# Identity made by GpSimd, a narrower load of constants and another order at the front of an attention and mixture-of-experts kernel

## The chip, the cores and the metric

The kernel runs on all eight cores of one Trainium2 chip, one launch, one sequence of the batch on each core; the cores exchange nothing. The metric is device time in microseconds (us) of the slowest core. Before the change the median of 3 runs is 134.35 us (133.38 to 134.5).

## The reference, cut to what matters

Each core computes, for its own sequence x (256 tokens of 128 channels), a layer norm, cross attention with 16 heads of 8 channels over a context of 256 tokens, a residual, a second layer norm, and a dense mixture of four experts (hidden size 2730), again with a residual.

```python
def layer(x, ctx, mask):
    x = x + attention(layernorm(x), ctx, ctx, mask)      # q from x; k, v from the context
    return x + experts(layernorm(x))

def attention(query, key, value, mask):
    q, k, v = proj(query, wq, bq), proj(key, wk, bk), proj(value, wv, bv)
    scores = where(mask == 0, -inf, q @ k.T / sqrt(8))
    return (softmax(scores) @ v) @ wo.T + bo
```

## The kernel before, in words

Each engine has a program of its own, written out by hand, and semaphores connect them. No scheduler moves anything: the order in the code is the order on the engine. The work falls into a front (loads, first layer norm, projections), eight attention units (two tiles of 128 queries by four groups of four heads), a transition (output projection, second layer norm), and 43 steps over the experts' weights.

The front is what the change touches. SyncE (SP, L251) issues all loads on one queue, in this order: x, the query and key weights, the context, the constants `cst` (182 columns: a 128x128 identity, then 54 columns of row masks, comparison tables and biases), the mask's first tile, the value weights, the mask's second tile, and so on. GpSimd (POOL, L317) fills constants and then takes the inverse deviations of x's two tiles (L328, a power). VectorE (DVE, L569) takes x's statistics, normalises both tiles (L535), copies the transposed tiles out of PSUM (`copy_xnT`, L558), and finishes each projection (`pack`, L545). ScalarE (ACT, L384) copies the query and key weights into a repeated layout (L391), waits for `cst`, and rounds each projection's low rows (`low_rows`, L400), which `pack` then uses. `by_head` (L246) spreads one group's queries over its four heads.

TensorE (PE, L842) begins with matmuls on constants (`keep_warm`, L839), which compute nothing that is used. Then come the projections in the order of the table `PROJ`. Its entries are (kind, group): kind 1 is the keys, from the context; kind 0 the queries, from the normalised and transposed x. Group 0's queries are projected for the first tile only, 128 columns; the second tile follows later (L864). `transpose_xn` (L834) turns a tile of x by a matmul with the identity. `PROJ` sets the order on PE, ACT and DVE alike.

The value matmuls (L856) wait for the value weights. The scores (L880), their row tops (L599 on DVE), the exponentials (L420 on ACT), transposes of the probabilities (L892) and the weighted values (L908) follow. The scores of groups 1 to 3 wait for `by_head` on POOL.

Of the kernel before, what the change touches and what calls it, by code (L numbers as in the profile page):

```python
# [13 lines left out]
P = 128  # L14
# [30 lines left out]
EPS = 1e-5  # L45


PROJ = [(1, 0), (1, 1), (0, 0), (0, 1), (1, 2), (0, 2), (1, 3), (0, 3)]
DIRECT = 2
FRONT_WARM, GAP_WARM, EARLY_WARM, TAIL_WARM = 22, 1, (2, 8), 8  # L50


C_ID, C_LO, C_HEAD, C_GE, C_GT, C_N = 0, P, P + 2, P + 6, P + 22, P + 38
C_BQK, C_ALL = C_N, C_N + 4 * G
# [25 lines left out]
def program(nc, x, ctxT, mask, wts, wo_heads, bv, bo, consts, wpair, wlast, biases, dbT, router, shares, out):  # L80
    ctx = ExitStack()
    with ctx:
        def sb(name, shape, dt=F32):
            return ctx.enter_context(nc.sbuf_tensor(name, shape, dt))

        def sem(name):
            return ctx.enter_context(nc.semaphore(name))


        cst = sb("cst", [P, C_ALL])  # L90
        ident = cst[:, C_ID:C_ID + P]
        w4 = sb("w4", [P, 4, P])
        wqk = sb("wqk", [P, 2, G, 4, 32])
        bqk_sb = cst[:, C_BQK:C_ALL].rearrange("p (a n g) -> p a n g", a=2, n=2)
# [8 lines left out]
        one = sb("one", [P, 1])  # L103
# [47 lines left out]
        xnT_bank, v_bank, warm_bank, idle_bank = bank[4], bank[3], bank[4], bank[1]  # L151
# [6 lines left out]
        def routing(at, *shape):  # L158
# [12 lines left out]
        s_x, s_cst, s_wqkv, s_wv, s_ctx = (sem("x_loaded"), sem("cst_loaded"), sem("wq_wk_loaded"),  # L171
                                            sem("wv_loaded"), sem("ctx_loaded"))
# [3 lines left out]
        s_pset = sem("pool_constants_made")  # L176
# [2 lines left out]
        s_proj, s_v, s_vaug = sem("qk_projected"), sem("v_projected"), sem("values_made")  # L179
        s_qkhi, s_pack = sem("qk_low_rows_rounded"), sem("qk_packed")  # L180
        s_late, s_late_lo, s_late_pack = sem("late_projected"), sem("late_low_rows_rounded"), sem("late_packed")
        s_rspread = sem("last_inverses_repeated")
        s_qhd, s_qhp = sem("qhead_made_vector"), sem("qhead_made_pool")
        s_mb, s_xb = sem("maskb_made"), sem("bias_added")
        s_sc, s_top, s_exp, s_pt = sem("scores_done"), sem("top_made"), sem("probs_made"), sem("probs_transposed")
# [49 lines left out]
        def packed(n, g):  # L235

            return PROJ.index((n, g)) + 1

# [13 lines left out]
        def _(sp):  # L252
            sp.dma_start(x0[:, :, :], x.rearrange("(p t) c -> p t c", t=QT)).then_inc(s_x, 16)
            sp.dma_start(w4[:, 0:2, :], wts[:, 0:2, :]).then_inc(s_wqkv, 16)
            sp.dma_start(ctx_sb[:, :], ctxT).then_inc(s_ctx, 16)
            sp.dma_start(cst[:, :], consts).then_inc(s_cst, 16)
            by_tile = mask.rearrange("(p t) k -> p t k", t=QT)
            sp.dma_start(mask_sb[:, 0, :], by_tile[:, 0, :]).then_inc(s_mask, 16)
            sp.dma_start(w4[:, 2:3, :], wts[:, 2:3, :]).then_inc(s_wv, 16)
# [57 lines left out]
        def _(pool):  # L317
            pool.memset(expo[:, :], -0.5).then_inc(s_pset, 1)
            pool.memset(one[:, :], 1.0).then_inc(s_pset, 1)
            pool.memset(vaug[:, :, :, DK:VW], 0.0).then_inc(s_pset, 1)  # L320
            pool.wait_ge(s_pset, 3)
            pool.memset(vaug[:, :, :, DK:DK + 1], 1.0).then_inc(s_pset, 1)
# [198 lines left out]
        def _(dve):  # L521
# [11 lines left out]
            def normalise(t, dst, src, m_v, r_s, inverted, made):  # L533
                dve.wait_ge(inverted, t + 1)
                dve.tensor_scalar(dst[:, t, :], src(t), m_v[:, t, 0:1], r_s[:, t:t + 1], ALU.subtract,  # L535
                                  ALU.mult).then_inc(made, 1)
# [4 lines left out]
            def pack(n, g):  # L541

                dve.wait_ge(s_qkhi, packed(n, g) if g < G - 1 else len(PROJ))
                w = width(n, g)
                dve.scalar_tensor_tensor(out=qkpack[:, g, n, 0:w], in0=proj_bank[n, g][:, 0:w],  # L545
                                         scalar=bqk_sb[:, 0, n, g:g + 1], in1=qkhi[:, g, n, 0:w].bitcast(F32),
                                         op0=ALU.add, op1=ALU.subtract).then_inc(s_pack, 1)
# [8 lines left out]
            def copy_xnT(t):  # L556
                dve.wait_ge(s_tx, t + 1)
                dve.tensor_copy(xnT[:, t * P:(t + 1) * P], xnT_bank[:, t * P:(t + 1) * P]).then_inc(s_xnT, 1)  # L558
# [16 lines left out]
            add_epsilon(1, mv, s_stat, s_var)  # L575
            for t in range(QT):
                normalise(t, xn, loaded_x, mv, rstd, s_rstd, s_xn)
            dve.wait_ge(s_cst, 16)
            copy_xnT(0)
            pack(*PROJ[0])  # L580
            copy_xnT(1)
            for n, g in PROJ[1:3]:
                pack(n, g)

            dve.wait_ge(s_pack, packed(0, 0))
            for j in range(0, HG, 2):
                by_head(dve, 0, j, j + 2, 0).then_inc(s_qhd, 1)
            pack(*PROJ[3])

            def tops(u):  # L590

# [234 lines left out]
        def _(pe):  # L826
            def project(n, g):
                moving, w = ctx_sb if n else xnT, width(n, g)
                pe.matmul(proj_bank[n, g][:, 0:w], wqk[:, n, g, :, :].rearrange("p q c -> p (q c)"), moving[:, 0:w],
                          start=True, stop=True).then_inc(s_proj, 1)  # L830

            def transpose_xn(t):
                pe.wait_ge(s_xn, t + 1)
                pe.transpose(xnT_bank[:, t * P:(t + 1) * P], xn[:, t, :], ident).then_inc(s_tx, 1)  # L834

            def keep_warm(count, dst):

                for _ in range(count):
                    pe.matmul(dst[:, 0:S], nc.const_aps.tensor(1.0, [P, P], BF16), nc.const_aps.tensor(1.0, [P, S], BF16),  # L839
                              start=True, stop=True)  # L840

            keep_warm(FRONT_WARM, warm_bank)  # L842
            pe.wait_ge(s_wqk, 1)
            pe.wait_ge(s_ctx, 16)
            project(*PROJ[0])
            pe.wait_ge(s_cst, 16)
            transpose_xn(0)
            project(*PROJ[1])
            keep_warm(GAP_WARM, idle_bank)
            pe.wait_ge(s_xnT, 1)  # L850
            transpose_xn(1)
            pe.wait_ge(s_wqk, 2)
            project(*PROJ[2])
            pe.wait_ge(s_wv, 16)
            for kt in range(QT):
# [301 lines left out]
```

## Time and profile before

| | |
|---|---|
| median of 3 runs | 134.35 us (133.38, 134.35, 134.5) |
| the profiled execution: device time | 133.6 us |
| its span on the slowest core (core 5) | 131.8 us; the other cores 130.6 to 130.9 |
| outside the span | 1.8 us |
| PE busy | 125.4 us, 95% of the span |
| ACT, DVE, POOL busy | 113.7, 99.2, 97.8 us |
| chain that ended last | PE 85%, DVE 5%, DMA 3%, SP's queue 2%, POOL 1%, issue 1% |
| granted clock of TensorE by the page | 0.9 or more of full speed in all 40 slices |

The span is the time from a core's first to its last instruction. The chain is followed back from the last instruction, at each step to what released it. Where a core is named below, the times are from that core's own start; the profile has all eight.

### The profile page before, as it was taken

To read this page: it belongs to the slowest core of one execution; us is meant where nothing else is said; L and a number is where in the kernel's file an instruction comes from. 1 tells how busy PE (TensorE), PEld (TensorE's weight loads), DVE (VectorE), ACT (ScalarE), POOL (GpSimd) and SP (SyncE) were. 2 spreads that over 40 slices of the span, in tenths; PEclk is the share of its full clock that TensorE was granted. 3 is DMA by queue.
4 is the path that set the end of the run, shared out by engine and by line. 5 is a ranking of instruction groups with operands and counts; after the bars stand their busy time and mean duration, and the time that the engine had idled before them with its cause. 6 is when DMAs were issued, how large, how long until landed. Compare 5 with 4: busy or idle time off the path is not lost.

```text
span 131.8 us, 3201 instructions; the slowest of 8 cores (130.6 to 131.8 us)
## 1 busy us (share of the span) xinstructions
PE 125.4 (95%) x1091; PEld 118.0 (90%) x1091; DVE 99.2 (75%) x276; ACT 113.7 (86%) x243; POOL 97.8 (74%) x72
## 2 busy tenths in 40 slices
PE   7998799999899999999999999999999999999980
PEld 5686688788699999999999999999999999999970
DVE  1489999997547997957685777678675797979950
ACT  4469999996589999999999999999999999999600
POOL 3348699992239999988889898989888898897000
PEclk9999999999999999999999999999999999999999
DMA  4749970433004677677889776668543888000001
GB/s 94 131 91 222 259 279 23 126 120 118 2 5 119 131 233 231 165 217 208 169 262 241 211 207 211 173 187 208 163 136 78 232 231 250 14 0 0 0 0 45
DMA packets 11645, 19.09 MB, mean 145 GB/s; under 512 B 2532, under 2 KB 6380, under 8 KB 11628
## 3 DMA queue, kind: packets, MB, share of 16 engines
q1 hardware_dynamic: 11628, 18.88, 52.5%
q8 instruction: 9, 0.15, 0.4%
q14 instruction: 8, 0.07, 0.2%
HBM read 18.74 MB, written 0.14 MB: 143 GB/s over the span
## 4 chain that ended last, share of the span: by engine, by line
PE 85%; DVE 5%; DMA 3%; SPq 2%; POOL 1%; issue 1%; ACT 0%
PE bank L1009 16%; PE bank L1012 15%; PE bank L1010 15%; PE bank L1044 8%; PE bank L1038 8%; PE bank L1039 8%; PE bank L892 5%; PE bank L908 3%; DMA w<-in_wts 3%; PE bank L880 3%; DVE bank L599 2%; DVE qkpack L545 1%; POOL qhead L246 1%; PE bank L856 1%; PE bank L922 0%
## 5 line engine op out<-in xcount | busy, mean ns | idle before, releaser
L362 POOL TENSOR_TENSOR wlo<-wraw,whi 128x768 fp32r<-128x768 f32 (+1 forms) x43 | 79.2, 1843 | 12.9 <-ACT whi L502 11.8
L737 DVE SCALAR_TENSOR_TENSOR bank<-bank,wbias,gact 128x256 f32<-128x256 f32 x84 | 37.0, 487 | 19.7 <-ACT gact L483 19.5
L1009 PE MATMUL bank<-xhi,whi 128*128 128x256 f32 x171 | 48.5, 284 | 0.0
L1012 PE MATMUL bank<-xlo,whi 128*128 128x256 f32 x171 | 48.0, 281 | 0.0
L1010 PE MATMUL bank<-xhi,wlo 128*128 128x256 f32 x171 | 48.0, 281 | 0.0
L483 ACT ACTIVATE gact<-bank,wbias 128x256 f32<-128x256 f32 x84 | 35.7, 484 | 2.8 <-PE bank L1012 1.0
L502 ACT ACTIVATE whi<-wraw 128x768 fp32r<-128x768 f32 (+1 forms) x40 | 34.6, 865 | 0.0
L1012 PEld LDWEIGHTS bank<-xlo,whi 128*128 128x128 f32 x171 | 32.4, 190 | 0.0
L1009 PEld LDWEIGHTS bank<-xhi,whi 128*128 128x128 f32 x171 | 32.2, 188 | 0.1
L1010 PEld LDWEIGHTS bank<-xhi,wlo 128*128 128x128 f32 x171 | 32.2, 188 | 0.0
L785 DVE TENSOR_TENSOR hlo<-bank,hhi 128x512 fp32r<-128x512 f32 x42 | 28.6, 680 | 0.3 <-ACT hhi L496 0.2
L496 ACT ACTIVATE hhi<-bank 128x512 fp32r<-128x512 f32 x42 | 25.7, 612 | 0.6 <-DVE bank L737 0.6
L1038 PE MATMUL bank<-hhi,whi 128*128 128x256 f32 x84 | 22.0, 284 | 0.0
L1039 PE MATMUL bank<-hhi,wlo 128*128 128x256 f32 x84 | 21.9, 282 | 0.0
L1044 PE MATMUL bank<-hlo,whi 128*128 128x256 f32 x84 | 17.0, 283 | 0.0
L1039 PEld LDWEIGHTS bank<-hhi,wlo 128*128 128x128 f32 x84 | 15.9, 190 | 0.0
L1038 PEld LDWEIGHTS bank<-hhi,whi 128*128 128x128 f32 x84 | 15.8, 188 | 0.0
L420 ACT ACTIVATE prob<-bank,negtop 128x256 f32<-128x256 f32 x32 | 13.3, 499 | 0.1
L1044 PEld LDWEIGHTS bank<-hlo,whi 128*128 128x128 f32 x84 | 13.0, 189 | 0.0
L599 DVE CUSTOM_DVE_ANT_0 bank<-bank,maskb 128x256 f32<-128x256 f32 x32 | 12.7, 448 | 0.0
L892 PE MATMUL bank<-cst,prob 128*128 128x128 f32 x64 | 9.5, 273 | 0.0
L246 POOL TENSOR_TENSOR qhead<-qkpack,cst 128x512 fp32r<-128x512 f32 x7 | 7.1, 1043 | 3.1 <-DVE qkpack L545 3.1
(136 smaller groups left out, 130.9 us busy)
## 6 DMA issues: line engine op xcount, KB each, us to landing
wraw<-in_wpair SPq DMA_DIRECT2D x40, 384.0 KB, 4.1
wraw<-in_wlast SPq DMA_DIRECT2D x6, 128.0 KB, 2.5
mixb<-shares SPq DMA_DIRECT2D x1, 512.0 KB, 6.0
mask_sb<-in_mask SPq DMA_DIRECT2D x2, 128.0 KB, 4.4
x<-in_x SPq DMA_DIRECT2D x1, 128.0 KB, 2.0
w<-in_wts SPq DMA_DIRECT2D x1, 128.0 KB, 2.6
ctx_sb<-in_ctxT SPq DMA_DIRECT2D x1, 128.0 KB, 3.6
w<-in_wts SPq DMA_DIRECT2D x2, 64.0 KB, 6.1
```

Of the source, the lines that this page charges most:

```text
L362: pool.tensor_tensor(lo[:, 0:w], raw[:, 0:w], hi[:, 0:w].bitcast(F32), ALU.subtract).then_inc(s_w, 1)
L483: ins = act.activation(gact[m % 2][:, c * S:(c + 1) * S], gate_bank[m % 2][:, c * S:(c + 1) * S], ACT.Silu, bias=wbias[:, e, chunk, 0:1])
L496: act.activation(hhi[slot(m, HID_RING)][:, :], up_bank[m % UP_RING][:, :], ACT.Copy).then_inc(s_hhi, 1)
L502: act.activation(whi[slot(m, SPLIT_RING)][:, 0:w], wraw[m % RAW_RING][:, 0:w], ACT.Copy).then_inc(s_wha, 1)
L737: ins = dve.scalar_tensor_tensor(out=dst, in0=dst, scalar=wbias[:, e, chunk, 1:2], in1=gact[m % 2][:, c * S:(c + 1) * S], op0=ALU.add, op1 ...
L785: dve.tensor_tensor(hlo[slot(m, HID_RING)][:, :], up_bank[m % UP_RING][:, :], hhi[slot(m, HID_RING)][:, :].bitcast(F32), ALU.subtract).the ...
L1009: pe.matmul(dst, hi, xhi[:, :], start=True, stop=False)
L1010: pe.matmul(dst, lo, xhi[:, :], start=False, stop=False)
L1012: return pe.matmul(dst, hi, xlo[:, :], start=False, stop=True)
L1038: pe.matmul(dst, hi[:, at[c]], high[c], start=opens, stop=False)
L1039: pe.matmul(dst, lo[:, at[c]], high[c], start=False, stop=False)
L1044: ins = pe.matmul(dst, hi[:, at[c]], low[c], start=False, stop=closes)
```

## The change

The identity leaves the load: POOL writes it into a tile of its own, `ident_sb`, with one select over a broadcast 1.0 (1.0 where row equals column, else 0.0), as its third instruction, ahead of the fills of `vaug`, `euler` and `oT`. The load of `cst` stands at its old place in SP's list and takes only the 54 other columns. PE begins with 20 instead of 22 matmuls on constants, turns x's first tile next, and no longer waits for `cst` anywhere. `PROJ` takes group 0's queries second and group 1's keys third. One matmul on constants after the first tile's turn goes. DVE copies both turned tiles before it waits for `cst`.

```diff
-PROJ = [(1, 0), (1, 1), (0, 0), (0, 1), (1, 2), (0, 2), (1, 3), (0, 3)]
+PROJ = [(1, 0), (0, 0), (1, 1), (0, 1), (1, 2), (0, 2), (1, 3), (0, 3)]
-FRONT_WARM, GAP_WARM, EARLY_WARM, TAIL_WARM = 22, 1, (2, 8), 8
+FRONT_WARM, GAP_WARM, EARLY_WARM, TAIL_WARM = 20, 1, (2, 8), 8
...
-        ident = cst[:, C_ID:C_ID + P]
+        ident_sb = sb("ident_sb", [P, P])
+        ident = ident_sb[:, :]
...
-            sp.dma_start(cst[:, :], consts).then_inc(s_cst, 16)
+            sp.dma_start(cst[:, C_LO:C_ALL], consts[:, C_LO:C_ALL]).then_inc(s_cst, 16)
...
             pool.memset(one[:, :], 1.0).then_inc(s_pset, 1)
+            pool.wait_ge(s_pset, 2)
+            pool.affine_select(ident, one[:, :].to_broadcast([P, P]), pattern=[[-1, P]], compare_op=ALU.is_equal, fill=0.0, base=0,
+                               channel_multiplier=1).then_inc(s_ident, 1)
             pool.memset(vaug[:, :, :, DK:VW], 0.0).then_inc(s_pset, 1)
...
+            copy_xnT(0)
+            copy_xnT(1)
             dve.wait_ge(s_cst, 16)
-            copy_xnT(0)
-            pack(*PROJ[0])
-            copy_xnT(1)
-            for n, g in PROJ[1:3]:
+            for n, g in PROJ[0:2]:
                 pack(n, g)

             dve.wait_ge(s_pack, packed(0, 0))
             for j in range(0, HG, 2):
                 by_head(dve, 0, j, j + 2, 0).then_inc(s_qhd, 1)
-            pack(*PROJ[3])
+            for n, g in PROJ[2:4]:
+                pack(n, g)
...
             keep_warm(FRONT_WARM, warm_bank)
+            pe.wait_ge(s_ident, 1)
+            transpose_xn(0)
             pe.wait_ge(s_wqk, 1)
             pe.wait_ge(s_ctx, 16)
             project(*PROJ[0])
-            pe.wait_ge(s_cst, 16)
-            transpose_xn(0)
-            project(*PROJ[1])
-            keep_warm(GAP_WARM, idle_bank)
             pe.wait_ge(s_xnT, 1)
             transpose_xn(1)
             pe.wait_ge(s_wqk, 2)
+            project(*PROJ[1])
             project(*PROJ[2])
```

On TensorE, at the start of the program, this stood before (bank6 and bank7 take the keys of groups 0 and 1, bank0 and bank2 the queries of groups 0 and 1, bank4 the turned x; the names in brackets are the semaphores waited for):

```order
L839 MATMUL bank4<-const-bfloat16-1.0 128x256 x22
L829 MATMUL bank6<-ctx_sb,wqk 128x256 [waits ctx_loaded,wqk_copied]
L834 MATMUL bank4<-cst,xn 128x128 [waits xn_made,cst_loaded]
L829 MATMUL bank7<-ctx_sb,wqk 128x256
L839 MATMUL bank1<-const-bfloat16-1.0 128x256
L834 MATMUL bank4<-cst,xn 128x128 [waits xn_made,xnT_copied]
L829 MATMUL bank0<-xnT,wqk 128x128 [waits wqk_copied]
L856 MATMUL bank3<-w4,ctx_sb 128x128 [waits wv_loaded]
```

and this stands there now:

```order
L843 MATMUL bank4<-const-bfloat16-1.0 128x256 x20
L838 MATMUL bank4<-ident_sb,xn 128x128 [waits xn_made,identity_made]
L833 MATMUL bank6<-ctx_sb,wqk 128x256 [waits ctx_loaded,wqk_copied]
L838 MATMUL bank4<-ident_sb,xn 128x128 [waits xn_made,xnT_copied]
L833 MATMUL bank0<-xnT,wqk 128x128 [waits wqk_copied]
L833 MATMUL bank7<-ctx_sb,wqk 128x256
L859 MATMUL bank3<-w4,ctx_sb 128x128 [waits wv_loaded]
```

The first turn moved ahead of the first projection, the wait for `cst` became one for the identity, and the keys of group 1 moved behind the queries of group 0.

On VectorE, from the first copy of a turned tile to group 1's queries, this stood before:

```order
L558 COPY xnT<-bank4 128x128 [waits xn_transposed,cst_loaded]
L545 SCALAR_TENSOR_TENSOR qkpack<-bank6,cst,qkhi 128x256 [waits qk_low_rows_rounded]
L558 COPY xnT<-bank4 128x128 [waits xn_transposed]
L545 SCALAR_TENSOR_TENSOR qkpack<-bank7,cst,qkhi 128x256 [waits qk_low_rows_rounded]
L545 SCALAR_TENSOR_TENSOR qkpack<-bank0,cst,qkhi 128x128 [waits qk_low_rows_rounded]
L246 TENSOR_TENSOR qhead<-qkpack,cst 128x2x128 [waits qk_packed]
L246 TENSOR_TENSOR qhead<-qkpack,cst 128x2x128
L545 SCALAR_TENSOR_TENSOR qkpack<-bank2,cst,qkhi 128x256 [waits qk_low_rows_rounded]
```

and this stands there now:

```order
L562 COPY xnT<-bank4 128x128 [waits xn_transposed] x2
L549 SCALAR_TENSOR_TENSOR qkpack<-bank6,cst,qkhi 128x256 [waits qk_low_rows_rounded,cst_loaded]
L549 SCALAR_TENSOR_TENSOR qkpack<-bank0,cst,qkhi 128x128 [waits qk_low_rows_rounded]
L247 TENSOR_TENSOR qhead<-qkpack,cst 128x2x128 [waits qk_packed]
L247 TENSOR_TENSOR qhead<-qkpack,cst 128x2x128
L549 SCALAR_TENSOR_TENSOR qkpack<-bank7,cst,qkhi 128x256 [waits qk_low_rows_rounded]
L549 SCALAR_TENSOR_TENSOR qkpack<-bank2,cst,qkhi 128x256 [waits qk_low_rows_rounded]
```

Both copies moved ahead of the first pack, and the pack of group 1's keys (bank7) moved from ahead of the two `by_head` to behind them.

On GpSimd, from the program's first fill to the inverse deviations, this stood before (ISA is the instruction that the profile calls MODIFY_POOL_CONFIG):

```order
L318 MEMSET expo 128x2
L319 MEMSET one 128x1
L320 MEMSET vaug 128x32x24
L322 MEMSET vaug 128x32
L323 MEMSET euler 128x2
L324 MEMSET oT 128x128
L328 ISA
L328 TENSOR_TENSOR rstd<-mv,expo 128x1 x2
```

and this stands there now:

```order
L319 MEMSET expo 128x2
L320 MEMSET one 128x1
L322 ISA
L322 AFFINE_SELECT ident_sb<-one 128x128
L324 MEMSET vaug 128x32x24
L326 MEMSET vaug 128x32
L327 MEMSET euler 128x2
L328 MEMSET oT 128x128
L332 TENSOR_TENSOR rstd<-mv,expo 128x1 x2
```

The select is new, and the configuration instruction moved with it from behind the fills to ahead of them.

## Rows read from the trace of the kernel before

**Rows 1.** Span and granted clock of the slowest of eight cores

```profile
core 5: 131.8 us, clock 0.999
```

**Rows 2.** Chain that ended last, core 5's front (start us, us, what)

```profile
3.03 4.14 DMA w<-in_wts
7.22 0.71 PE bank L856 x4
...
8.51 0.57 ACT qkhi L400
9.11 0.32 DVE qkpack L545
...
15.66 0.51 PE bank L880 x2
```

**Rows 3.** Timeline: VectorE and SP's queue of core 7, then SP's queue of core 5

```profile
9.49 0.48 DVE L545 SCALAR_TENSOR_TENSOR qkpack<-bank,cst,qkhi 128x256 fp32r<-128x256 f32 x1 [0.44 <-ACT qkhi L400]
128.75 0.34 SPq L312 DMA_DIRECT2D outT<-result  x1
...
128.42 0.34 SPq L312 DMA_DIRECT2D outT<-result  x1
```

**Rows 4.** Busy time by stretch, core 5: attention units, experts' steps

```profile
15.60:32.90 17.30, 17.22 (x228) 14.23 (x229) 16.19 (x66) 15.76 (x44) 14.54 (x13) 1.00 0.44 142
35.40:128.40 93.00, 92.53 (x775) 92.18 (x774) 70.82 (x162) 85.61 (x173) 74.34 (x41) 1.00 0.55 152
```

**Rows 5.** Timeline, TensorE of core 4, then TensorE and VectorE of core 3

```profile
6.43 0.33 PE L834 MATMUL bank<-cst,xn 128*128 128x128 f32 x1 [0.52 <-DMA cst<-in_consts]
...
6.05 0.67 PE L829 MATMUL bank<-ctx_sb,wqk 128*128 128x256 f32 x2 [0.49 <-DMA ctx_sb<-in_ctxT]
...
7.42 0.48 DVE L545 SCALAR_TENSOR_TENSOR qkpack<-bank,cst,qkhi 128x256 fp32r<-128x256 f32 x1 [0.19 <-ACT qkhi L400]
...
9.49 0.48 DVE L545 SCALAR_TENSOR_TENSOR qkpack<-bank,cst,qkhi 128x256 fp32r<-128x256 f32 x1
```

**Rows 6.** Issues and rate of the loads, core 5, 1.5 to 7.2 us

```profile
GB/s 0 50 216 237 252 230 108 244 302 137 58 172 230 176 112 82 29 129 235 240 207 49 14 7 7 0 7 151 266 234 119 43 90 198 324 338 356 252 94 65
DMA packets 1113, 0.86 MB, mean 151 GB/s; under 512 B 119, under 2 KB 1113, under 8 KB 1113
...
cst<-in_consts SPq DMA_DIRECT2D x1, 91.0 KB, 3.3
```

**Rows 7.** Timeline of GpSimd, then the inverse deviations' line by itself, core 5

```profile
0.79 0.74 POOL L320 MEMSET vaug<- 128x768 f32 x1
...
1.68 0.20 POOL L324 MEMSET oT<- 128x128 f32 x1
3.62 1.07 POOL L328 TENSOR_TENSOR rstd<-mv,expo 128x1 f32<-128x1 f32 x2 [1.74 <-DVE mv L531]
7.02 1.08 POOL L338 TENSOR_SCALAR maskb<-mask_sb 128x256 bf16<-128x256 int32 x1 [2.33 <-DMA mask_sb<-in_mask]
...
L328 POOLq MODIFY_POOL_CONFIG  x2: 11/11/11, 1.8 to 1.9; - x2
```

**Rows 8.** Timeline of TensorE and VectorE, core 5's front

```profile
0.76 4.70 PE L839 MATMUL bank<-const-bfloat16-1.0 128*128 128x256 bf16 x22 [0.76 <-PEq L1149]
...
4.21 0.35 DVE L535 TENSOR_SCALAR xn<-x,mv,rstd 128x128 f32<-128x128 f32 x1 [0.32 <-POOL rstd L328]
...
5.33 0.67 PE L829 MATMUL bank<-ctx_sb,wqk 128*128 128x256 f32 x2
5.84 0.27 PE L834 MATMUL bank<-cst,xn 128*128 128x128 f32 x1
...
6.22 0.29 DVE L558 COPY xnT<-bank 128x128 f32<-128x128 f32 x1 [1.15 <-PE bank L834]
...
8.07 0.76 DVE L246 TENSOR_TENSOR qhead<-qkpack,cst 128x256 fp32r<-128x256 f32 x2
...
11.83 1.07 PE L839 MATMUL bank<-const-bfloat16-1.0 128*128 128x256 bf16 x8
```

More of the change, by code:

```diff
@@ L181, in program @@
         s_late, s_late_lo, s_late_pack = sem("late_projected"), sem("late_low_rows_rounded"), sem("late_packed")
-        s_rspread = sem("last_inverses_repeated")
+        s_rspread, s_ident = sem("last_inverses_repeated"), sem("identity_made")
         s_qhd, s_qhp = sem("qhead_made_vector"), sem("qhead_made_pool")
```

## The prediction, made before the changed kernel ran

> **What bounds the kernel now.** I read the spans first [rows 1]: the slowest core's span is 131.8 us, and 1.8 us lie outside it, which makes the 133.6 of the profiled execution. Then the busy time by stretch [rows 4]: in the experts' steps PE is busy for 92.53 of 93.00 us, in the attention units for 17.22 of 17.30. From 15.6 us on PE has no gaps to give back, so whatever moves the first of these matmuls moves the end. Third the chain of the front [rows 2]. On core 5 it leads from the issue of the value weights at 3.03, 4.14 us to their landing at 7.17, over the value matmuls at 7.22 and a projection to ACT's `low_rows` at 8.51, to DVE's `pack` of group 1's queries at 9.11, and by way of DVE and POOL to PE at 15.66.
>
> That this `pack` sets the end can be read by comparing cores [rows 2, 3]: core 5 starts it at 9.11 and issues the output at 128.42, 119.31 later; core 7 starts it at 9.49 and issues at 128.75, 119.26 later. A core that is 0.38 late in the front is 0.33 late at the end. So the change is worth what it takes off the start of this `pack`, on the core that ends last.
>
> The cores aren't late for the same reason, which is why one core's chain doesn't do here. On cores 5 and 7 DVE idles before that `pack` (0.44 on core 7 [rows 3]), as PE had waited for the value weights. On core 4 PE waits 0.52 for `cst` before x's first turn at 6.43 [rows 5]. On core 3 the context is late: its first projection starts at 6.05 after 0.49 of waiting for it, the first `pack` follows at 7.42, and then DVE works without a pause until 9.49 [rows 5].
>
> **The change part by part.**
>
> *The smaller load.* `cst` has 91.0 KB [rows 6]; 54 of 182 columns are 27 KB, so 64 KB less stand ahead of the mask and the value weights in the one queue. The count of rows stays 128, and SP's issue stays as it is. Bounds: if the rows cost by their number, the landing doesn't move, 0; if bytes set it at the mean rate of this stretch, 151 GB/s, 65,536 bytes are 0.43 us [rows 6]. The stretch isn't even: five slices of 0.14 us move 0 to 14 GB/s, those that flow mostly 200 to 350 [rows 6]. The standstill isn't made of bytes and won't shrink. At 250 GB/s the 64 KB are 0.26, and I take 0.25. The Trainium skill (DMA: Bandwidth & Descriptors, Specifications) puts the least size for full rate at 512 bytes and says that smaller writes become read-modify-write. The new rows have 216 bytes, so by it the low end is nearer; no row of this trace shows such rows.
>
> *The identity on POOL.* Cost, bounded from both sides: the select makes 128 columns. The fill of the same shape takes 0.20, the mask's operation over twice the columns 1.08 [rows 7]. I take 0.5. The configuration instruction moves with it, from 1.8 to about 0.8. What follows it shows no duration of its own: the power at 3.62 comes 1.74 us behind the last fill, and the row names DVE's variance as what ended that idle time [rows 7]. So the configuration costs between 0 and 1.74 us, hidden so far; I take 0. The identity then stands at 0.8 + 0.5 = 1.3, by the upper ends at 0.8 + 1.74 + 1.08 = 3.6. PE asks for it when 20 matmuls are done, at about 5.0. Queued behind the select are the fills of `vaug`, `euler` and `oT`, 0.79 to 1.88 now [rows 7], and the inverse deviations, wanted at 3.6. With 0.5 the fills end at 2.4, no loss; with the upper ends at 4.7, and the deviations are 1.1 late.
>
> The price of late deviations: from their start to the end of the first normalised tile are 0.94 (3.62 to 4.21 + 0.35 [rows 8]); then the turn and, 0.16 on, the first projection; from a first projection to its `pack` 1.37 (6.05 to 7.42 [rows 5]); from there to the last `pack` 2.07 (7.42 to 9.49 [rows 5]) less one copy of 0.2, near 1.9. That is 4.4 after the deviations: 8.0 if they start at 3.6, 9.1 by the upper ends. The latest core stands at 9.49 now. So nothing is lost until configuration and select together pass about 3.2 us; the rows bound them at 2.8.
>
> The Trainium skill (GPSIMD Engine Reference, Instruction dispatch) budgets about 6 us of invisible code loading for the first call behind such a configuration. This trace disagrees: the first call comes 1.8 us behind it and waited for DVE [rows 7]. By that figure, as an estimate, the deviations would start near 8.3 and the kernel would lose about 3 us, giving about 137.
>
> *PE's order.* 22 matmuls from 0.76 until 5.33 are 0.208 each [rows 8], so two fewer free PE 0.42 earlier, near 4.9. The first tile is normalised at 4.56 [rows 8], so the turn runs at once, the copy (0.29, issued 0.38 after the turn starts [rows 8]) at 5.3 instead of 6.22. PE's rest up to the value matmuls is the first projection (0.67 with its tail), the second turn, 128 columns of queries, 256 of keys, about 1.2 from the context's landing. On core 4 the wait of 0.52 goes, and the value weights come next, 0.4 earlier than now. On cores 5 and 7 PE gains nothing by itself, since the weights land last there. The matmul on constants that goes ran in a wait: 0.
>
> *DVE's order.* Both copies now run while DVE idles (1.15 before 6.22 [rows 8]). The pack of group 1's keys moves behind `by_head` (0.76 for both halves [rows 8]), so between `by_head` and the critical `pack` stand 0.4 that stood ahead of it. On core 5: first pack 1.37 behind the projection at 5.33, so 6.7, queries 7.1, `by_head` 7.5 to 8.25, keys to 8.6. The critical `pack` can move from 9.11 to 8.6 at most, 0.5, before DVE is its limit. On core 3 DVE is already the limit: one copy of 0.2 leaves the busy stretch, and ACT's order costs some of it back. I take 0.15 there.
>
> *The sum.* Cores 5 and 7: the landing, -0.25. Core 4: -0.4. Core 3: -0.15. The cores that are latest in the front (3 and 7, both 9.49 [rows 3, 5]) gain 0.15 and 0.25, and so does core 5, which ends last by the time that its output takes after the issue (128.42 to 131.8) and not by its front. I take -0.25: 133.6 - 0.25 = 133.35 for an execution like the profiled one. The executions shown (133.38, 133.6, 134.35, 134.5) have a mean 0.35 above the profiled one, and the median of the three runs lies 0.75 above it. I add the 0.35, here and for each rival: **133.7 us**. About 1% (1.3 us) is what a measurement of this kernel can tell from no change, so I forecast the same time, a little lower.
>
> **The rivals.**
>
> *The rows cost by their number, the landing stays.* For it: the standstill with 0 to 14 GB/s [rows 6]. Against: the slices around it flow at a steady rate. Cores 5 and 7 keep their start, the others come down to them: 0 to -0.1, 133.9.
>
> *Bytes at the mean rate.* 64 KB are worth 0.43, just under DVE's limit of 0.5: 133.5. Against it speaks the same standstill.
>
> *POOL is late (slower).* Configuration and select take more than 3.2 us together, because the select needs code that the power did not. Each further microsecond costs one. With twice the hidden bound, 3.5 + 1.08 = 4.6: +1.4, 135.35. For it: the select is a kind of operation that the trace doesn't have. Against: 2.8 is what the rows allow.
>
> *The clock (slower).* PE's first matmuls are 0.208 apart; the eight at 11.83 are (1.07 - 0.27)/7 = 0.114 apart [rows 8]. So the front began at the lower level, 1.2 GHz, though the view grants 0.999 over the whole [rows 1]; from the spacing the rise fell inside or just behind the long row. Now it starts with 20 matmuls and may wait for the context behind the turn, at about the place where the clock rose. If it stayed at 1.2 GHz up to 15.6, the chain's 0.71 of value matmuls and 0.67 of projection take some 0.6 more each: +1.2, 135.15. Against: cores 3 and 4 idle here now, by 0.49 and 0.52 [rows 5], and the stretches behind run at the higher level.
>
> **How the numbers follow.** Forecast (0.1 to 0.35 off) 0.52, landing stays 0.23, mean rate 0.13, POOL late 0.07, clock 0.05. The first three all lie within 1%, and the scatter of executions (133.38 to 134.5) is wider than what separates them; it gives 0.04 for faster by over 1% and 0.01 back from the slow cases, which else hold 0.12. So faster 0.04, same 0.85, slower 0.11. The range is 132.9 to 134.9: the lowest execution less 0.45 and the highest, 134.5, plus 0.4 for deviations that are late by the upper ends on a core that gains nothing else. It leaves out the two slow cases and a little at the low end.
>
> **What would show it.** Right: the value weights land about 0.25 earlier after their issue; POOL's select ends before 2 us and the deviations still start when DVE's variance is made; the first turn starts near 5.0; the copies end before the first pack; DVE's `pack` of group 1's queries starts at 8.8 to 9.35 on every core; from it to the output's issue are 119.3 as before. Wrong: a gap between the configuration and the select, deviations that wait for POOL, matmuls 0.2 us apart after 6 us, or an end that moves by more than this `pack`.

## The result, and the profile after

The changed kernel takes **147.0 us** (median of 6 executions, 146.02 to 147.31), the kernel before 133.52 in the same comparison (6 executions, 133.21 to 134.5): ratio 1.0998, 95% interval 1.0918 to 1.1078. The forecast was 133.7 in a range of 132.9 to 134.9. It was wrong by 13 us. Every execution of the changed kernel had a fallen clock on some cores, so the ratio sets fallen executions against undisturbed ones.

The first view to read is the span and mean granted clock of each core of the changed kernel's profiled execution; it answers to [rows 1].

```profile
core 0: 131.3 us, clock 1.000
core 1: 130.7 us, clock 0.996
core 2: 144.0 us, clock 0.825
core 3: 143.7 us, clock 0.826
core 4: 144.1 us, clock 0.827
core 5: 144.4 us, clock 0.827
core 6: 144.5 us, clock 0.827
core 7: 143.8 us, clock 0.827
```

The same program, loads and amount of work take 131 us on two cores and 144 on six. The six differ by their clock, and the loss is nearly the same on each. The fallen cores come as neighbours: (2,3), (4,5), (6,7). In the other five executions too neighbours fell together or not at all; in sum 18 of 24 pairs fell, in each execution two to four of the four. The 6 executions of the kernel before have no time over 134.5, so none of them can have had a fall of this size.

Where it falls is read from the stretches of TensorE, here core 5 and then core 0 (us, PE's busy time and instructions, granted clock, DMA share, GB/s; answers to [rows 4]).

```profile
core 5: us, PE busy (x), PEclk, DMA share, GB/s
5.00:7.50 2.50, 2.15 (x13) 1.00 0.58 169
7.50:10.00 2.50, 2.50 (x17) 1.00 0.23 57
10.00:11.50 1.50, 1.44 (x9) 1.00 0.77 212
11.60:34.00 22.40, 21.71 (x237) 0.81 0.50 153
40.00:128.40 88.40, 88.40 (x666) 0.81 0.58 160
...
core 0: us, PE busy (x), PEclk, DMA share, GB/s
...
7.50:10.00 2.50, 1.96 (x13) 1.00 0.44 106
10.00:11.50 1.50, 1.50 (x10) 1.00 0.93 246
11.60:34.00 22.40, 21.08 (x257) 1.00 0.48 148
40.00:128.40 88.40, 88.40 (x745) 1.00 0.56 160
```

Core 5 has the full clock (2.4 GHz) up to 11.5 us and 0.81 of it from there, a level between 1.2 and 2.4 GHz, until its work ends. The trace's clock records put the fall at 10.2 to 11.5 us on the six cores and its value at 0.8125. In the experts' steps both cores keep PE busy all the time (88.40 of 88.40), but core 0 gets through 745 matmuls where core 5 gets through 666. That is 1.119 times the time per matmul; the clock alone would give 1/0.8125 = 1.23, so part of a matmul's spacing at the full clock isn't the clock's. The duration of one matmul in the profile grows less, from 284 to 305 ns (1.07): on core 5 matmuls follow one another every 133 ns (88.4 us over 666), so their durations overlap, and the count in a full stretch is the better measure (mean ns of one, core 5, then core 0):

```profile
L1012 PE MATMUL bank<-xhi,whi 128*128 128x256 f32 x171 | 52.2, 305 | 0.0
...
L1012 PE MATMUL bank<-xhi,whi 128*128 128x256 f32 x171 | 48.5, 284 | 0.0
```

The constant on which the forecast rested, 119.3 us from the last `pack` of the front to the output's issue [rows 2, 3], now stands beside its loss. Timeline of core 0 (`pack`, issue), then core 5 (L549 with its first and last start, issue):

```profile
9.93 0.49 DVE L549 SCALAR_TENSOR_TENSOR qkpack<-bank,cst,qkhi 128x256 fp32r<-128x256 f32 x1 [0.95 <-ACT qkhi L404]
129.22 0.34 SPq L313 DMA_DIRECT2D outT<-result  x1
...
L549 DVE SCALAR_TENSOR_TENSOR qkpack<-bank,cst,qkhi x2: 477/478/479, 8.8 to 9.2; 128x256 fp32r<-128x256 f32 x2
142.25 0.34 SPq L313 DMA_DIRECT2D outT<-result  x1
```

Core 0: 129.22 - 9.93 = 119.29, as before. Core 5: 142.25 - 9.2 = 133.05, that is 13.8 more. The front isn't to blame: core 5's `pack` stands at 9.2, core 0's, the latest of all, at 9.93, and core 0 ends 13 us sooner.

The front itself did what the diff says. GpSimd, core 5 (answers to [rows 7]):

```profile
1.00 0.29 POOL L322 TENSOR_SCALAR_AFFINE_SELECT ident_sb<-one 128x128 f32<-128x128 f32 x1
...
2.13 0.20 POOL L328 MEMSET oT<- 128x128 f32 x1
3.73 1.07 POOL L332 TENSOR_TENSOR rstd<-mv,expo 128x1 f32<-128x1 f32 x2 [1.40 <-DVE mv L535]
...
L322 POOLq MODIFY_POOL_CONFIG  x2: 11/11/11, 0.9 to 0.9; - x2
```

The select starts 0.1 behind the configuration and takes 0.29; the identity stands at 1.3. The fills end 0.45 later than before (2.33 against 1.88), and the inverse deviations still wait for VectorE's variance. TensorE of core 5 (answers to [rows 8]):

```profile
0.83 4.42 PE L843 MATMUL bank<-const-bfloat16-1.0 128*128 128x256 bf16 x20 [0.83 <-PEq L1152]
5.05 0.42 PE L838 MATMUL bank<-ident_sb,xn 128*128 128x128 f32 x1
5.82 0.76 PE L833 MATMUL bank<-ctx_sb,wqk 128*128 128x256 f32 x2 [0.35 <-DMA ctx_sb<-in_ctxT]
6.42 0.27 PE L838 MATMUL bank<-ident_sb,xn 128*128 128x128 f32 x1
...
7.19 0.61 PE L859 MATMUL bank<-w,ctx_sb 128*128 128x128 f32 x4
```

The first turn runs at 5.05, and on this core the value matmuls no longer wait. The value weights land 3.3 us after their issue at 3.10, against 4.14 before [rows 2]. On seven cores they take 2.8 to 3.5, where all eight took 3.9 to 4.5 before; on core 0 they take 4.9, and its value matmuls wait:

```profile
8.04 0.71 PE L859 MATMUL bank<-w,ctx_sb 128*128 128x128 f32 x4 [1.01 <-DMA w<-in_wts]
```

Whether the narrower load did this is asked below.

### The profile page after: what moved, and what is told of

Read it like the earlier page. It is cut to its first block, busy times and chain, and to the rows that moved or that the text cites. A ratio compares the mean times of both kernels' runs of the same rounds, so it can differ in the third digit from the quotient of the medians.

```text
span 144.0 us, 3197 instructions; the slowest of 8 cores (130.7 to 144.5 us)
## 1 busy us (share of the span) xinstructions
PE 138.9 (96%) x1088; PEld 131.0 (91%) x1088; DVE 100.3 (70%) x276; ACT 114.7 (80%) x243; POOL 97.7 (68%) x73
## 4 chain that ended last, share of the span: by engine, by line
PE 87%; DVE 6%; DMA 2%; POOL 1%; ACT 1%; issue 1%; SPq 0%; DVEq 0%; ACTq 0%
PE bank L1015 16%; PE bank L1012 16%; PE bank L1013 16%; PE bank L1042 8%; PE bank L1047 8%; PE bank L1041 8%; PE bank L895 5%; PE bank L911 4%; PE bank L883 3%; DMA w<-in_wts 2%; DVE qkpack L549 2%; DVE bank L603 2%; POOL qhead L247 1%; PE bank L925 1%; DVE qhead L247 1%
## 5 line engine op out<-in xcount | busy, mean ns | idle before, releaser
L1012 PE MATMUL bank<-xhi,whi 128*128 128x256 f32 x171 | 52.3, 306 | 0.0
L1015 PE MATMUL bank<-xlo,whi 128*128 128x256 f32 x171 | 52.2, 305 | 0.0
L1013 PE MATMUL bank<-xhi,wlo 128*128 128x256 f32 x171 | 52.2, 305 | 0.0
L1015 PEld LDWEIGHTS bank<-xlo,whi 128*128 128x128 f32 x171 | 37.8, 221 | 0.0
L1013 PEld LDWEIGHTS bank<-xhi,wlo 128*128 128x128 f32 x171 | 37.7, 221 | 0.0
L1012 PEld LDWEIGHTS bank<-xhi,whi 128*128 128x128 f32 x171 | 37.7, 221 | 0.0
L1041 PE MATMUL bank<-hhi,whi 128*128 128x256 f32 x84 | 24.1, 305 | 0.0
L1041 PEld LDWEIGHTS bank<-hhi,whi 128*128 128x128 f32 x84 | 18.5, 220 | 0.0
L1042 PEld LDWEIGHTS bank<-hhi,wlo 128*128 128x128 f32 x84 | 18.5, 220 | 0.0
L895 PE MATMUL bank<-ident_sb,prob 128*128 128x128 f32 x64 | 11.1, 306 | 0.0
```

The source lines that it names most:

```text
L1012: pe.matmul(dst, hi, xhi[:, :], start=True, stop=False)
L1013: pe.matmul(dst, lo, xhi[:, :], start=False, stop=False)
L1015: return pe.matmul(dst, hi, xlo[:, :], start=False, stop=True)
L1041: pe.matmul(dst, hi[:, at[c]], high[c], start=opens, stop=False)
L1042: pe.matmul(dst, lo[:, at[c]], high[c], start=False, stop=False)
```

## The experiments

A mean clock of 0.82 to 0.84 on a pair of neighbours is called an **early fall** below, 0.86 to 0.88 a **late fall**. Only profiled executions show the point in time: 0.82 to 0.83 went with falls at 9.9 to 11.5 us, 0.867 with one at 42 (run f1). For other executions the mean clock is all there is. Shares are given in pairs; the four pairs of one execution aren't independent of each other, so executions stand beside them. Four pairs with a mean clock of 0.92 to 0.96 are in neither column; each stood beside a pair with an early fall in the same execution. Ratios of time are those of executions in which no core's clock fell.

The runs went to four chips: a1 to b3 to one, c1 to c4 to another (the "second chip" of the expectations from d1 on), d1 to d4 to the third, e0 to e3 to the fourth, f0 and f1 again to the second. Which chip the first comparison ran on isn't on record.

| run | executions, of them with an early fall | pairs: early, late, of all | ratio of undisturbed executions |
|---|---|---|---|
| changed kernel, first comparison | 6, 6 | 18, 0 of 24 | none |
| a1 22 constants | 11, 1 | 1, 1 of 44 | 0.9984 [0.9955, 1.0013] |
| a2 full load | 11, 2 | 2, 1 of 44 | 0.9983 [0.9953, 1.0013] |
| b1 identity and load alone | 10, 0 | 0, 0 of 40 | 0.9999 [0.997, 1.0027] |
| b3 before, 20 constants | 10, 0 | 0, 4 of 40 | 1.0013 [0.9977, 1.0049] |
| c1 changed kernel again | 8, 2 | 3, 3 of 32 | 0.9955 [0.9914, 0.9996] |
| c2 gap restored | 10, 3 | 3, 2 of 40 | 0.9977 [0.9923, 1.0032] |
| c3 26 constants | 4, 0 | 0, 3 of 16 | none |
| c4 22 constants | 10, 1 | 1, 3 of 40 | 0.9977 [0.9939, 1.0015] |
| d1 changed, real front | 10, 1 | 1, 3 of 40 | 1.0019 [0.9985, 1.0053] |
| d2 before, real front | 10, 0 | 0, 2 of 40 | 0.9966 [0.9944, 0.9988] |
| d3 changed, values fourfold | 6, 6 | 12, 0 of 24 | none |
| d4 before, values fourfold | 10, 0 | 0, 3 of 40 | 1.0059 [1.003, 1.0088] |
| e0 = d3 | 5, 2 | 3, 2 of 20 | none |
| e1 old table | 5, 4 | 6, 0 of 20 | none |
| e2 turn second | 10, 1 | 1, 3 of 40 | 1.0073 [1.0027, 1.0118] |
| e3 constants back | 4, 1 | 1, 1 of 16 | none |
| f0 = d3 | 6, 5 | 13, 0 of 24 | none |
| f1 later start | 8, 7 | 7, 3 of 32 | none |
| kernel before, beside a1 to f1 | 103, 2 | 2, 22 of 412 | 1 |

### Which part: the constants, the load, the identity (a1, a2, b1, b3)

Three theories at the start. WARM: the constant matmuls that were taken out let the clock fall. EARLY: the value weights land sooner, so real matmuls follow one another sooner and more closely. ORDER: it is the new order of the work. Besides, it may not be the kernel at all, but that chip. ("Real" are the matmuls on data, unlike those on constants.)

a1, the changed kernel with the two constant matmuls back:

```diff
-FRONT_WARM, GAP_WARM, EARLY_WARM, TAIL_WARM = 20, 1, (2, 8), 8
+FRONT_WARM, GAP_WARM, EARLY_WARM, TAIL_WARM = 22, 1, (2, 8), 8
```

> The changed kernel with 22 instead of 20 matmuls on constants in front. Theory WARM: the granted clock falls to 0.81 at 10 to 11.5 us because the rise to full clock no longer falls into the constant matmuls but into real ones (in the changed kernel three cores rose at 5.8 to 6.5, behind the constant matmuls); with 22 all cores stay at 1.00 and the time is 133.0. Theory EARLY: it falls because the value weights land at 5.9 to 6.6 instead of 6.9 to 7.55 and PE's real work has no wait left; 22 changes nothing, clock 0.81 to 0.83 on most cores, 146 to 147.

a2, the changed kernel with the full load of 182 columns:

```diff
-            sp.dma_start(cst[:, C_LO:C_ALL], consts[:, C_LO:C_ALL]).then_inc(s_cst, 16)
+            sp.dma_start(cst[:, :], consts).then_inc(s_cst, 16)
```

> The changed kernel, but the load of constants takes all 182 columns again (the identity in it is not used; POOL still makes the one that is). Theory EARLY: the mask and the value weights land as late as before (7.2 to 7.5), PE waits there again, the clock stays at 1.00 and the time is 133.3 to 133.8. Theory WARM or a theory on PE's order: still 0.81 to 0.83 and 146 to 147.

b1, the kernel before with GpSimd's identity and the narrow load only; table, turn and constants stay as they were:

```diff
-        ident = cst[:, C_ID:C_ID + P]
+        ident_sb = sb("ident_sb", [P, P])
+        ident = ident_sb[:, :]
-            sp.dma_start(cst[:, :], consts).then_inc(s_cst, 16)
+            sp.dma_start(cst[:, C_LO:C_ALL], consts[:, C_LO:C_ALL]).then_inc(s_cst, 16)
+            pool.wait_ge(s_pset, 2)
+            pool.affine_select(ident, one[:, :].to_broadcast([P, P]), ...).then_inc(s_ident, 1)
-            pe.wait_ge(s_cst, 16)
+            pe.wait_ge(s_ident, 1)
             transpose_xn(0)
```

> The kernel before with only the identity from POOL and the load of 54 columns; PE's, ACT's and DVE's order and 22 constant matmuls as before. Theory EARLY: the value weights land at 6 to 6.5, PE's real work is without a wait, the clock falls to 0.81 to 0.83 on most cores, 146 to 147. Theory WARM or ORDER: the clock stays, the time is 132.8 to 133.3.

b3, the kernel before with 20 constant matmuls:

```diff
-FRONT_WARM, GAP_WARM, EARLY_WARM, TAIL_WARM = 22, 1, (2, 8), 8
+FRONT_WARM, GAP_WARM, EARLY_WARM, TAIL_WARM = 20, 1, (2, 8), 8
```

> The kernel before with 20 instead of 22 constant matmuls in front and nothing else. Theory WARM: the clock falls, 146 to 147. Theory EARLY or ORDER: no change, 133.4 to 133.6, clock 1.00, since PE waits for the constants and the value weights as before.

Medians: 132.49 (a1), 132.85 (a2), 132.98 (b1), 133.68 (b3), against 132.87 for the kernel before. Early falls came only in the two kernels with the new order, 1 and 2 of 44 pairs each, and so rarely that the medians don't show them. WARM as the only cause is out: a1 has its 22 constants and fell once to 146.03; b3 lacks two and had late falls only, four, of a kind that hits the kernel before too. The identity and the load alone (b1) had no fall of either kind in 10 executions. And the share is another one here than in the first comparison.

a1, a2, b1 and b3 also measure the load. From issue to landing the value weights take 3.2 to 3.8 us (a1) and 3.1 to 3.5 (b1) with the narrow load, 2.9 to 3.8 (a2) and 3.0 to 3.7 (b3) with the full one: no difference. The gain of 0.25 that I gave it isn't there. EARLY by that road falls too.

### The kernel or the chip (c1 to c4)

c1 is the changed kernel, unaltered. c2 puts one constant matmul back ahead of the second turn:

```diff
             project(*PROJ[0])
+            keep_warm(GAP_WARM, idle_bank)
             pe.wait_ge(s_xnT, 1)
```

c3 and c4 are the changed kernel with `FRONT_WARM` 26 and 22.

> The changed kernel itself, beside the same kernel with 22 constant matmuls on one chip. Theory KERNEL (the two missing constant matmuls, or the order, bring the lower clock on any chip): 0.82 to 0.83 on most cores in most executions, 146 to 147. Theory CHIP (the lower clock hangs mostly on the chip and the moment): mostly 132.4 to 133.4 with a few executions at 143 to 147, as the versions next to it.

> The changed kernel with one constant matmul put back between the first projection and the second turn. Theory KERNEL by the missing gap matmul: the clock stays at 1.00 where the changed kernel beside it falls. Theory KERNEL by the front's count: it falls as the changed kernel does, 146 to 147. Theory CHIP: like its neighbours.

> The changed kernel with 26 constant matmuls. PE's turn waits 6 x 0.21 = 1.3 us longer, to 6.0 to 6.3, the values start near 7.5: if the clock stays, 133.2 to 133.6. Theory KERNEL by the front's count: clock 1.00 in every execution. Theory EARLY (PE's real work starts sooner after the launch): also 1.00. Theory CHIP: lower clock as often as its neighbours.

> The changed kernel with 22 constant matmuls, a second time, beside the changed kernel. Theory KERNEL by the front's count: 132.4 to 133.4 with clock 1.00 in at least 9 of 10 executions while the changed kernel beside it is at 146 to 147. Theory CHIP: both alike.

Medians 137.68, 137.97, 142.92 and 133.51, against 133.45. On this chip late falls were common, in the kernel before too (8 of 92 pairs, 142.8 to 143.6 us); c3's three long times are all late falls. Early falls: 3 of 32 pairs (c1), 3 of 40 (c2), 1 of 40 (c4), none in the 92 pairs of the kernel before. So neither KERNEL (146 to 147 in most executions) nor CHIP (as often as its neighbours) came out whole: the early falls came in the changed kernel and its variants, but the share differs widely, 18 of 24 against 3 of 32 for the same program. With shares of a few per cent c2 to c4 tell nothing apart. A kernel was needed that falls often.

### More real work on TensorE, in the new order and in the old (d1 to d4)

d1 and d2 start real matmuls sooner, d3 and d4 make the stretch of real matmuls longer; each in the changed kernel and in the kernel before. d1 (and d2, with 22 for 20):

```diff
-            keep_warm(FRONT_WARM, warm_bank)
+            keep_warm(FRONT_WARM - 10, warm_bank)
+            pe.wait_ge(s_x, 16)
+            for _ in range(6):
+                pe.matmul(warm_bank[:, 0:P], x0[:, 0, :], x0[:, 1, :], start=True, stop=True)
```

> The changed kernel; ten of its twenty constant matmuls give way to six fp32 matmuls of x's two tiles (128x128 each, result unused), begun when x has landed at about 2.9 us. So TensorE works on real data some 2 us sooner. Theory DENSE (the early fall comes when real data has kept TensorE busy from early on; the new order matters only by starting that sooner): early falls, that is executions at a mean clock of 0.82 to 0.84, on over 30% of the pairs of neighbouring cores, against 3 of 32 for the changed kernel on the second chip. Theory ORDER (it is what follows in the new order, not how early real data starts): as the changed kernel runs on this chip, 0 to 10% of pairs. Undisturbed executions: 132.5 to 134.5 us.

> The kernel before with the same six fp32 matmuls of x in place of ten of its twenty-two constant matmuls. DENSE: early falls here too, in about the same share of pairs as in d1_changed_real_front. ORDER: none at 0.82 to 0.84, as in all executions of the old order so far (0 of over 300 pairs); falls at 0.87 may come, they hit the kernel before too. Undisturbed executions: 133 to 135 us.

d3 and d4:

```diff
-            for kt in range(QT):
+            for kt in [0, 1, 0, 1, 0, 1, 0, 1]:
                 ins = pe.matmul(v_bank[:, kt * P:(kt + 1) * P], ctx_sb[:, kt * P:(kt + 1) * P], w4[:, 2, :],
```

> The changed kernel with the value matmuls issued four times over (eight instead of two, the same result written again). This lengthens the stretch of real fp32 work from about 6.5 us by 1.3 to 1.8 us. DENSE: more early falls than the changed kernel, over 30% of pairs. ORDER: 0 to 10% of pairs. Undisturbed executions: 0.5 to 2 us over the kernel before, since the last critical pack comes later.

> The kernel before with the value matmuls issued four times over. DENSE: early falls at 0.82 to 0.84 appear in the old order, in 10% of pairs or more. ORDER: none. Undisturbed executions: 0.5 to 2 us over the kernel before.

d1 and d2 gave 1 and 0 of 40 pairs: real work 2 us sooner isn't what counts, against DENSE. Medians 133.58, 132.91 and, for the kernel before, 133.36. d3 and d4 are the experiment that decided. d3 has a median of 147.12, with an early fall in 6 of 6 executions; d4 has 134.15, with none in 10, on the same chip and with the same real work. Clock of three cores of d3's profiled execution, then the medians of the two dies of d4's:

```profile
core 1: 132.0 us, clock 1.000
core 2: 144.8 us, clock 0.824
core 3: 144.8 us, clock 0.824
```

```profile
die 0 (median of its cores): 131.4 us, clock 1.000
die 1 (median of its cores): 131.7 us, clock 1.000
```

Neither theory came out as written. DENSE wanted d4 to fall (0 of 40 pairs), ORDER wanted d3 not to (12 of 24). It seems to be both: in the new order a longer stretch of real matmuls raises the share (12 of 24 pairs against 1 of 40 for d1; the changed kernel itself wasn't run on this chip), in the old order the same length brings no early fall. It isn't that TensorE rests in d4: from 5 to 10 us its profiled execution keeps PE busy for 4.68 to 5.00 of 5 us on every core, d3's for 4.11 to 5.00. d3 and d4 differ by the whole change, identity, load and constants too, so which part it is was still to be asked. And d3 is the kernel that falls often.

### Which part of the order (e0 to e3)

All four keep the fourfold values. e0 is d3 again, as the yardstick of its chip. e1 has the old table on PE, ACT and DVE:

```diff
-PROJ = [(1, 0), (0, 0), (1, 1), (0, 1), (1, 2), (0, 2), (1, 3), (0, 3)]
+PROJ = [(1, 0), (1, 1), (0, 0), (0, 1), (1, 2), (0, 2), (1, 3), (0, 3)]
-            for n, g in PROJ[0:2]:
+            for n, g in PROJ[0:3]:
-            for n, g in PROJ[2:4]:
+            for n, g in PROJ[3:4]:
```

e2 has the first turn behind the first projection, as before:

```diff
-            pe.wait_ge(s_ident, 1)
-            transpose_xn(0)
             pe.wait_ge(s_wqk, 1)
             pe.wait_ge(s_ctx, 16)
             project(*PROJ[0])
+            pe.wait_ge(s_ident, 1)
+            transpose_xn(0)
```

e3 has 22 constants and c2's constant matmul.

> The same kernel as d3_changed_values_fourfold, as the yardstick of whichever chip this is. If its early falls are the kernel's and not that chip's: 30 to 70% of pairs again at 0.82 to 0.84, median 146 to 147 us. If they were the third chip's: under 10% of pairs, median 133 to 135 us.

> d3 with the projections in the old order (group 1's keys second, group 0's queries third) on all three engines; x's first tile is still turned first, and the constant matmuls stay out. Theory TABLE (group 0's queries second is what brings the early falls): none or under a quarter of e0's share of pairs. Theories TURN and CONSTANTS: about e0's share.

> d3 with the first turn back behind the first projection; the table is the new one, the constant matmuls stay out. Theory TURN (the turn first lets real work begin some 0.3 us sooner and run on without a wait): none or under a quarter of e0's share. TABLE and CONSTANTS: about e0's share.

> d3 with 22 constant matmuls ahead and one between the first projection and the second turn; turn first and new table stay. Theory CONSTANTS (matmuls on constants between the real ones hold the early fall off): none or under a quarter of e0's share. TABLE and TURN: about e0's share.

Medians 144.17, 147.1, 134.13 and 139.03. e0's share came out at the low end, 3 of 20 pairs (15%), below the 30 to 70% that I expected, but in 2 of 5 executions. TABLE is out: with the old table 6 of 20 pairs fell, in 4 of 5 executions. For TURN speaks e2: with the turn second 1 of 40, in 1 of 10 executions, against 9 of 40 and 6 of 10 for e0 and e1 together; beside e0 alone (2 of 5) it could be chance. e2 keeps POOL's identity, the narrow load, the new table and the 20 constants, so without the turn's new place all these together brought one early fall in 40 pairs. e3 (1 of 16) is too short to say anything of CONSTANTS.

e2 isn't the old order in full: there the keys of group 1 and a constant matmul stand between the two turns, here nothing does. So beside the later start (5.16 against 5.05 on the core shown) the turn's place makes a wait. Timeline of TensorE, core 2 of e2, then core 2 of e0:

```profile
5.16 0.67 PE L833 MATMUL bank<-ctx_sb,wqk 128*128 128x256 f32 x2 [0.17 <-DMA ctx_sb<-in_ctxT]
5.67 0.27 PE L838 MATMUL bank<-ident_sb,xn 128*128 128x128 f32 x1
6.32 0.33 PE L838 MATMUL bank<-ident_sb,xn 128*128 128x128 f32 x1 [0.39 <-DVE xnT L562]
```

```profile
5.05 0.42 PE L838 MATMUL bank<-ident_sb,xn 128*128 128x128 f32 x1
5.28 1.07 PE L833 MATMUL bank<-ctx_sb,wqk 128*128 128x256 f32 x2
6.19 0.27 PE L838 MATMUL bank<-ident_sb,xn 128*128 128x128 f32 x1
```

In e2 the second turn waits 0.39 for the copy of the first, right behind it; in e0 the first projection lies between the turns and hides the copy.

### Sooner, or unbroken (f0, f1)

f0 is d3 a third time; f1 is d3 with `FRONT_WARM` 26.

> The same kernel as d3 and e0, the yardstick of this chip: early falls at 0.82 to 0.84 on 12 of 24 pairs on the third chip and 3 of 20 on the fourth, so 10 to 50% here, in half or more of the executions.

> d3 with 26 instead of 20 constant matmuls ahead of the first turn, so all real work on TensorE, the first turn still first and nothing between, starts 0.6 to 1 us later in the core's own time (first turn at 5.6 to 6, as late as in e2 and d4). Theory SOONER (it is the earlier start of real work, by some 0.35 us, that brings the early fall): under a quarter of f0's share of pairs. Theory UNBROKEN (it is real work without a wait or a matmul on constants from the first turn to the values): about f0's share. Undisturbed executions: 0.4 to 0.9 us above those of f0.

f0: 147.55, 13 of 24 pairs, 5 of 6 executions. f1: 147.51, 7 of 32 pairs, 7 of 8 executions. SOONER wanted under a quarter of f0's share; f1 has 0.40 of it (22% against 54%), and as many executions fall. UNBROKEN wanted about the same share of pairs. So fewer pairs fall with the later start, but the fall stays, and neither theory came out whole. The start alone can hardly be why d4 has no early fall either: in the profiled executions f1's first turns start at 5.26 to 6.22, and d4's first projections, ahead of which no real matmul runs, at 5.02 to 5.41, though on another chip. f0 also shows that the chip of c1 can fall often: 3 of 32 pairs there, 13 of 24 with the fourfold values at another hour.

f1's profiled execution is the most telling trace: three fates in one execution. Stretches of TensorE, cores 0, 3 and 6:

```profile
core 0: us, PE busy (x), PEclk, DMA share, GB/s
...
12.00:34.00 22.00, 21.32 (x224) 0.81 0.50 152
...
44.00:128.40 84.40, 84.40 (x636) 0.81 0.63 167
...
core 3: us, PE busy (x), PEclk, DMA share, GB/s
5.00:10.00 5.00, 5.00 (x38) 1.00 0.66 205
...
35.00:42.00 7.00, 6.61 (x50) 1.00 0.01 2
44.00:128.40 84.40, 84.40 (x712) 1.00 0.60 163
...
core 6: us, PE busy (x), PEclk, DMA share, GB/s
...
35.00:42.00 7.00, 6.74 (x50) 1.00 0.01 2
44.00:128.40 84.40, 84.40 (x635) 0.81 0.59 162
```

Core 0 fell early, core 6 in the experts' steps behind 42 us, core 3 never, and once fallen core 0 and core 6 do the same number of matmuls (636, 635 against 712). Core 3 had no idle time on TensorE from 5 to 10 us and kept its clock; core 0's first projection had waited 0.40 for ScalarE, and its pair fell:

```profile
5.93 0.70 PE L833 MATMUL bank<-ctx_sb,wqk 128*128 128x256 f32 x2 [0.40 <-ACT wqk L395]
```

So an unbroken front is not enough for a fall, and a wait ahead of the first projection doesn't prevent one.

## Why the prediction was wrong

**The step that failed is the clock.** I held the granted clock fixed behind 15.6 us ("the stretches behind run at the higher level") and priced the one clock rival as a late rise that ends at 15.6, +1.2, with a chance of 0.05. The clock did decide, but by a fall at 10 to 11.5 us to 0.8125 that lasts to the end: +13.8 on core 5. The price of a fall is the share that it costs, times the time that is left: here 13.8 of 119.3 us, near 12%, as nearly the whole kernel was left. In my sum the 119.3 from `pack` to output was a constant; it is one only at one clock. No row of the kernel before shows a fall, but its 0.999 over one profiled execution told nothing of how near it stood to one: beside the experiments its clock fell late on 22 of 412 pairs and early on 2.

The Trainium skill (TensorE: Matmul & The Clock Gate, Seeing it yourself) describes a limiter of the peak current that takes the clock to 13/16 while several cores of a die run dense matmuls, for the whole die, and holds it as long as the load lasts. The level and the holding agree with the rows above (0.81 from the fall to the end). That it is the whole die doesn't: in f1 cores 0 and 1 fell, 2 and 3 of the same die didn't. The same section of the Trainium skill says to budget that level for sustained dense matmuls on all cores; the kernel before had no fallen pair in 80 of its 103 executions beside the experiments. The forecast gave such a fall no chance of its own, on the 0.999 of one execution [rows 1]; one execution tells nothing of an event that comes in some.

**The smaller load, -0.25: not shown.** Landing after the issue is the same with either load on one chip (a1, b1 against a2, b3). My second case, that the landing stays, was the better one. In the first pair of profiles seven of eight cores landed sooner, but the full load lands as soon in a2 and b3 (2.9 to 3.8), so the width isn't what did that. The prediction says that no row shows rows under 512 bytes; [rows 6] do count 119 such packets, but give no time for them.

**GpSimd: right.** Select 0.29 where I took 0.5, configuration without a cost, deviations released by VectorE.

**PE's and DVE's order: right in place, small in effect.** First turn at 4.69 to 5.14 over the eight cores (near 5.0 forecast); the critical `pack` at 8.4 to 9.9, where 8.8 to 9.35 was forecast for every core. The 9.9 is core 0's, behind its late weights. Undisturbed executions of the changed order are 0.2 to 0.5% faster (0.9984, 0.9983, 0.9955, 0.9977, 0.9977), of which only c1's interval leaves 1 out; d1, with other work in its front, has 1.0019, and d2, in the old order, gains as much (0.9966). The -0.25 of the sum is 0.2%, so the sum fits the executions whose clock stands; but the landing that it took for cores 5 and 7 has no ground, so the fit is in part luck, and it isn't what the kernel's median is made of.

**What is shown and what is open.** Shown: the whole loss comes with the granted clock, and the change raises the chance of an early fall. With the fourfold values 6 of 6 executions fell early against 0 of 10 (d3, d4); without them 10 of 64 executions of the changed kernel and its variants (a1, a2, c1 to c4, d1), against 1 of 79 of the kernel before beside them. The table isn't what does it (e1), and a later start doesn't take the fall away (f1). Likely, but on 10 executions a side: that the first turn's place counts (e2). Argued only: that a current limit is behind it; no run measures a current. Open: what about the turn's place does it, the wait of 0.39, the later start, or what VectorE and ScalarE do at the same time; whether the constants matter (e3); and why the same program fell on 18 of 24 pairs at first and on 3 of 32 later, where chip and hour weren't separated. The changed kernel with only the turn put back, without fourfold values, was not run; the nearest kernel, b1, has no fall in 40 pairs and no gain either (0.9999). No version that was run beats the kernel before by more than 0.5%.

## What to carry to other kernels

When a change moves TensorE's first real matmuls, read the granted clock core by core in many executions, and put a fall of the clock among the rivals at the price of all the time behind it (here 11 to 12% of 120 us), however small the front's own gain: 0.3 us can't pay for a rise of a few per cent in the chance of losing 13. To find the cause of a fault that comes in some executions only, first build a variant in which it comes often, and send it along as a yardstick on each chip.

## What the runs showed of the hardware that was not expected

- A granted clock of 0.8125, held from the fall to the end of the work, with 1.119 times the time per matmul in the experts' steps (745 against 666 matmuls in 88.4 us).
- In every execution recorded, both cores of a pair, (0,1), (2,3), (4,5) or (6,7), had the same fate, while another pair of the same die could keep 1.00.
- Two points of falling in the profiled executions: 9.9 to 11.5 us in the front, and 42 us, some microseconds into the experts' steps. The kernel before has the mean clock that went with the later one (0.86 to 0.87) on 22 of 412 pairs.
- The same program fell on 18 of 24 pairs in one comparison and on 3 of 32 in another.
